# Second window load of each step on GpSimd's queue, the next image's chain some steps earlier, smaller transfers, and the upsampling passes in another order

**Profile.** The page is one execution under the profiler, slowest core; times in us unless marked ns, Lnnn a source line. Parts: engine busy times, 40 slices in busy tenths (PEclk is TensorE's granted clock), DMA queues, the critical chain, the costliest instruction groups (busy, mean ns, idle before and its releaser), DMA issues.

```text
span 552.9 us, 7797 instructions; the slowest of 8 cores (544.9 to 552.9 us)
## 1 busy us (share of the span) xinstructions
PE 484.2 (88%) x2667; PEld 417.5 (75%) x2667; DVE 329.6 (60%) x722; ACT 227.8 (41%) x398; POOL 193.9 (35%) x312
## 2 busy tenths in 40 slices
PE   0399959897999998869977999988899999899996
PEld 0255959887588886758966999987758888689996
DVE  5662547896532366739755365889463152777774
ACT  0421523284320034536672353347343002687673
POOL 8320153566042021683546004466406002242210
PEclk9989978999999999869998599999999999999999
DMA  8640882000110236836954110000010004647842
GB/s 209 195 160 16 255 259 79 2 0 7 47 27 6 76 89 177 249 89 156 287 150 125 52 40 1 0 1 1 23 44 15 5 1 142 175 132 206 211 137 76
DMA packets 43221, 54.19 MB, mean 98 GB/s; under 512 B 8969, under 2 KB 30757, under 8 KB 43183
## 3 DMA queue, kind: packets, MB, share of 16 engines
q1 hardware_dynamic: 34143, 38.16, 23.6%
q0 software_dynamic: 3840, 7.07, 5.1%
q10 hardware_dynamic: 5200, 8.48, 5.1%
HBM read 40.29 MB, written 11.72 MB: 94 GB/s over the span
## 4 chain that ended last, share of the span: by engine, by line
PE 59%; DVE 15%; DMA 9%; POOL 8%; issue 4%; ACT 3%; SPq 2%; POOLq 0%; ACTq 0%; DVEq 0%
PE psum L1679 57%; DMA reg_a<-in_w2T 4%; POOL reg_y L771 2%; DMA agent_scratch<-reg_m 2%; DMA xin<-in_x 2%; DVE reg_f_r L1563 1%; DVE reg_f_r L449 1%; DVE reg_a_r L1481 1%; PE psum L1880 1%; ACT reg_a L903 1%; SPq L490 1%; DVE reg_a L1421 1%; DVE reg_m_r L1481 1%; POOL reg_m L755 1%; POOL reg_y L769 1%
## 5 line engine op out<-in xcount | busy, mean ns | idle before, releaser
L1563 DVE TENSOR_TENSOR reg_f_r<-reg_a,reg_f_r 117x512 fp32r<-117x512 f32 x90 | 65.0, 724 | 55.4 <-ACT reg_f_r L903 54.9
L490 POOL DMA_DIRECT2D reg_a<-grid_scratch x60 | 35.6, 594 | 140.5 <-DVE reg_f_r L1563 71.2
L1114 ACT ACTIVATE reg_y<-psum 128x512 f32<-128x512 f32 x90 | 53.7, 597 | 70.3 <-PE psum L1679 70.3
L1679 PEld LDWEIGHTS psum<-op_dn,reg_y 128*128 128x128 f32 x512 | 70.7, 201 | 6.1 <-DVE reg_y L1598 0.2
L903 ACT ACTIVATE reg_f_r<-reg_a 117x512 fp32r<-117x512 f32 (+1 forms) x102 | 63.5, 624 | 23.2 <-DMA reg_a<-grid_scratch 15.7
L1679 PE MATMUL psum<-reg_f_r,op_up 119*128 119x512 f32 x192 | 63.9, 443 | 9.7 <-DVE reg_f_r L1563 9.2
L1679 PE MATMUL psum<-op_dn,reg_y 128*128 128x117 f32 (+5 forms) x512 | 69.9, 281 | 0.0
L1679 PE MATMUL psum<-reg_a_r,reg_f_r 128*128 128x392 f32 x264 | 65.5, 348 | 4.2 <-DVE reg_a_r L1481 2.8
L1679 PEld LDWEIGHTS psum<-reg_a_r,reg_f_r 128*128 128x128 f32 x264 | 48.8, 192 | 5.6 <-issue 4.4
L799 POOL TENSOR_TENSOR reg_a<-reg_a 128x512 f32<-128x512 f32 x16 | 24.3, 1537 | 67.2 <-ACT reg_a L903 67.2
L1679 PEld LDWEIGHTS psum<-reg_f_r,op_up 119*128 119x128 f32 x192 | 33.2, 200 | 17.0 <-DVE reg_f_r L1563 9.5
(11 more groups left out here) (204 smaller groups left out, 972.0 us busy)
## 6 DMA issues: line engine op xcount, KB each, us to landing
reg_a<-grid_scratch SPq DMA_DIRECT2D x86, 117.0 KB
reg_a<-grid_scratch POOLq DMA_DIRECT2D x42, 117.0 KB, 3.4
xin<-in_x SPq DMA_DIRECT2D x8, 512.0 KB, 6.0
reg_a<-in_x_turned SPq DMA_DIRECT2D x4, 1024.0 KB, 8.5
grid_scratch<-reg_a SPq DMA_DIRECT2D x32, 128.0 KB, 2.9
out<-x SPq DMA_DIRECT2D x16, 256.0 KB
reg_a<-grid_scratch SPq DMA_DIRECT2D x34, 110.0 KB
reg_a<-grid_scratch POOLq DMA_DIRECT2D x18, 110.0 KB, 3.4
```

The lines of the kernel that those rows point to most:

```text
L490: eng.dma_start(raw[0:rows * cols_, g % RAW, CELL * j:CELL * j + CELL], bass.AP(tensor=grid_dram.tensor, offset=cell(pair, k0, l0), ap=ste ...
L1114: act.activation(ypt[:, s % RING, :], psum[:, 6 + s % 2, :], ACT.Prelu, alpha=SLOPE).then_inc(leaky_ready, 1)
L1563: dve.tensor_tensor(win_lo[0:WIN_N, s % 2, :], raw[0:WIN_N, (STEPS * b + s) % RAW, :], win_hi[0:WIN_N, s % 2, :].bitcast(F32), ALU.subtrac ...
L1679: return pe.matmul(out_, lhsT, rhs, start=start, stop=stop, **kw)
```

**Old kernel.**

| what | value |
| --- | --- |
| median of 3 runs | 553.76 us |
| profiled execution: its own time | 554.67 us |
| profiled execution: span of the slowest core | 552.9 us |
| spans of the 8 cores | 544.9 to 552.9 us |
| PE busy (TensorE matmul) | 484.2 us, 88% |
| PEld busy (weight load) | 417.5 us, 75% |
| DVE busy (VectorE) | 329.6 us, 60% |
| ACT busy (ScalarE) | 227.8 us, 41% |
| POOL busy (GpSimd) | 193.9 us, 35% |

**Computes.**

```python
# x: (16, 512, 32, 32) float32
x = x + attention_block(group_norm(x))     # layer 0
x = x + filtered_lrelu(group_norm(x))      # layer 1

def attention_block(x):                    # 8 heads, 49 agents
    q, k, v = ...                          # x @ q_w.T, x @ kv_w.T
    a = adaptive_avg_pool(x, 7); ...       # mixed view of the channels, 3x3 depthwise conv, norm, relu, 1x1 conv
    agg = softmax(a @ k.T * scale) @ v
    out = softmax(q @ a.T * scale) @ agg @ proj_w.T + proj_b
    return relu(out @ enh1_w.T + enh1_b) @ enh2_w.T + enh2_b + out

def filtered_lrelu(x):                     # 12-tap separable filters
    y = upsample_2x(x, up_filter) + bias
    y = clip(leaky_relu(y, 0.2) * sqrt(2), -256, 256)
    return downsample_2x(y, down_filter)
```

**Change tried.**

- The second load of every step goes to GpSimd's queue; `on_pool` and `raw_loads` are gone.
- The next image's chain is done in earlier steps: statistics in step 9 (was 15), the pooled agents in 16 (22), the mixing in 19 (24), the taps from 24 on (28), the 1x1 convolution in 32 (36), the turn of the agents in 41 (43). `next_rows` sums the rows of several regions in one instruction.
- Loads are split: `xT` of the second image comes in 8 transfers over 8 steps, and `x` tiles 2 and 3 in two steps. Two stores of turned blocks come after the first two window loads. The agents' bounce to DRAM has a step of its own.
- `x2_norm(3, ...)` goes from GpSimd (step 9) to VectorE (steps 9 and 10); the second pair's turns start at step 11 (was 10).
- In the first image `w2` is split for tiles 3 and 4 (was 1 and 2), GpSimd subtracts its low part between its `q_norm` calls, and the second half of `xT` is loaded ahead of `clear_borders`.
- `up` does its two passes on the window's high part first, then waits for the low part.

```diff
-LAST_BN_AT, STAT1_AT, NORM1_AT, X2N_AT, TURN1_AT = 1, 2, 3, 9, 10
+LAST_BN_AT, STAT1_AT, NORM1_AT, X2N_AT, TURN1_AT = 1, 2, 3, (9, 10), 11
-STORE1_AT = (19, 20, 22, 23)
+STORE1_AT, EARLY = (20, 21, 23, 24), 2
...
-PW_LOAD_AT, XT_LOAD_AT, OUT_AT, MIX_OUT_AT = RAW + 2, (26, 31), (27, 36), 32
+PW_LOAD_AT, X_LOAD_AT, XT_LOAD_AT, OUT_AT, MIX_OUT_AT, PW_OUT_AT = RAW + 2, (7, 8), 29, (27, 37), 27, 41
+W2_AT = (3, 4)
...
-ROWS_AT, BN_AT = (4, 5, 6, 7, 14, 17, 18), (9, 10, 13, 14)
-STAT_AT, NORM_AT, XN_AT = 15, 16, (26, 28, 30, 32)
-COLS_AT = {17: (0, 1), 18: (2, 3), 19: (4, 5), 20: (6,)}
-POOLED_AT, MIX_AT, CONV_AT, PW_AT, TURN_AT = 22, 24, 28, 36, 43
-NEXT_ROWS_AT = {3: (0,), 4: (1,), 6: (2,), 7: (3,), 9: (4,), 10: (5,), 12: (6,)}
+BN_AT = (5, 6, 7, 8)
+STAT_AT, NORM_AT, XN_AT = 9, 10, (26, 28, 30, 32)
+COLS_AT = {12: (0, 1), 13: (2, 3), 14: (4, 5), 15: (6,)}
+POOLED_AT, MIX_AT, CONV_AT, PW_AT, TURN_AT = 16, 19, 24, 32, 41
+NEXT_ROWS_AT = {0: (0, 1), 4: (2, 3)}
...
@@ SyncE @@
                 load_window(sp, b, s, 0, raw_load)
-                if not on_pool(s):
-                    load_window(sp, b, s, 1, raw_load)
...
+            sp.wait_ge(w_split, 2)
+            load_xT(0, range(NT // 2, NT))
             clear_borders()
-            sp.wait_ge(w_split, 2)
-            load_xT(0, 1)
...
-                for q in range(BLOCKS):
-                    store_block(b, 0, q)
-                for s in range(RAW):
+                store_block(b, 0, 0)
+                store_block(b, 0, 1)
+                for s in range(STEPS):
                     load_windows(b, s)
-                if ahead:
-                    load_x(b + 1, (2, 3))
-                for s in range(RAW, STEPS):
-                    load_windows(b, s)
+                    if s == EARLY - 1:
+                        store_block(b, 0, 2)
+                        store_block(b, 0, 3)
...
+                    if s in X_LOAD_AT:
+                        load_x(b + 1, (2 + X_LOAD_AT.index(s),))
...
+                    if 0 <= s - XT_LOAD_AT < NT:
+                        if s == XT_LOAD_AT:
+                            sp.wait_ge(block_stored[BLOCKS - 1], 32 * (2 * b + 2))
+                        load_xT(b + 1, range(s - XT_LOAD_AT, s - XT_LOAD_AT + 1))
...
@@ GpSimd @@
+            def next_rows(ts):
+
+                plane = xin[:, ts].rearrange("p t (h w) -> p t h w", h=H)
+                for first in range(2):
+                    step = WIN[first + 2][0] - WIN[first][0]
+                    regions = range(first, POOL, 2)
+                    sums = rowsum[:, ts, first:POOL:2, :]
+                    near = [plane[:, :, r:r + step * (len(regions) - 1) + 1:step, :] for r in range(*WIN[first])]
+                    link(pool.tensor_tensor(sums, near[0], near[1], ALU.add))
+                    for rows in near[2:-1]:
+                        link(pool.tensor_tensor(sums, sums, rows, ALU.add))
+                    pool.tensor_tensor(sums, sums, near[-1], ALU.add).then_inc(rows_ready, 1)
...
-                    if step < STEPS and on_pool(step):
+                    if step < STEPS:
                         ring_free(pool, b, step)
                         load_window(pool, b, step, 1, raw_load_pool)
...
@@ ScalarE @@
-                    if b == 0 and n in (1, 2):
+                    if b == 0 and n in W2_AT:
 
                         act.wait_ge(w2_load, 16)
...
@@ TensorE, up(s) @@
-                    pe.wait_ge(win_low, STEPS * b + s + 1)
+                    pe.wait_ge(win_high, STEPS * b + s + 1)
...
-                        ins = mm3(psum[:, 6 + s % 2, cs], high, low, win_hi[rows, s % 2, cs], win_lo[rows, s % 2, cs], True, True)
+                        mm(bank, low, win_hi[rows, s % 2, cs], True, False)
+                        mm(bank, high, win_hi[rows, s % 2, cs], False, False)
+                        if n == 0:
+                            pe.wait_ge(win_low, STEPS * b + s + 1)
+                        ins = mm(bank, high, win_lo[rows, s % 2, cs], False, True)
```

More of the change, by code:

```diff
@@ L387, in build @@
         border_zeroed = sem("border_zeroed")
-        x2n_ready = [sem("x2n_ready_act"), sem("x2n_ready_dve"), sem("x2n_ready_pool")]
+        x2n_ready = [sem("x2n_ready_act"), sem("x2n_ready_dve")]
         turn_made, turn_ready = sem("turn_made"), sem("turn_ready")
@@ L572, in _, with load_xT @@
             agent_bounce(0, first=True)
-            def load_xT(i, half):
-                ns = slice(NT // 2 * half, NT // 2 * half + NT // 2)
-                sp.dma_start(xT[:, ns, :], x_turned[i, ns].rearrange("n p c -> p n c")).then_inc(xT_loaded[half], 16)
+            def load_xT(i, tiles_):
+                ns = slice(tiles_[0], tiles_[-1] + 1)
+                sp.dma_start(xT[:, ns, :], x_turned[i, ns].rearrange("n p c -> p n c"))\
+                    .then_inc(xT_loaded[tiles_[0] // (NT // 2)], 16)
             sp.wait_ge(pe_p1, CT)
-            load_xT(0, 0)
+            load_xT(0, range(NT // 2))
             sp.wait_ge(bias_split, 1)
@@ L653, in image @@
                         load_pw()
-                    if s in XT_LOAD_AT:
-                        sp.wait_ge(block_stored[BLOCKS - 1], 32 * (2 * b + 2))
-                        load_xT(b + 1, XT_LOAD_AT.index(s))
+                    if 0 <= s - XT_LOAD_AT < NT:
+                        if s == XT_LOAD_AT:
+                            sp.wait_ge(block_stored[BLOCKS - 1], 32 * (2 * b + 2))
+                        load_xT(b + 1, range(s - XT_LOAD_AT, s - XT_LOAD_AT + 1))
                     if s == MIX_OUT_AT:
                         mix_bounce(b + 1)
-                if ahead:
-                    agent_bounce(b + 1)
+                    if s == PW_OUT_AT:
+                        agent_bounce(b + 1)
                 store(b, 1, 0)
@@ L797, in x_center @@
                     pool.wait_ge(means_ready, b + 1)
-                    pool.wait_ge(xT_loaded[n // (NT // 2)], 16 * (b + 1))
+                    pool.wait_ge(xT_loaded[n // (NT // 2)], 16 * (1 + b * NT // 2))
                     pool.tensor_tensor(xT[:, n, :], xT[:, n, :], means, ALU.subtract).then_inc(xT_ready, 1)
@@ L828, in image @@
                     x_center(n)
-                if b == 0:
-                    for half in range(2):
+                for n in range(NT - 1):
+                    q_norm(n)
+                    if b == 0 and n in (1, 2):
+                        half = n - 1
                         ks = slice(CT // 2 * half, CT // 2 * half + CT // 2)
@@ L835, in image @@
                                            ALU.subtract).then_inc(w_split, 1)
[L836 to L839, removed]
+                    if 3 <= n < 6:
+                        x_center(n + 1)
+                    if n == 5:
+                        x_center(NT - 1)
                 for k in range(1, NT):
@@ L872, in image @@
                     s = step - LEAD
[L873 to L878, removed]
                     if not ahead:
@@ L881, in image @@
                     if s in NEXT_ROWS_AT:
[L882 to L888, removed]
+                        ts = NEXT_ROWS_AT[s]
+                        pool.wait_ge(x2_ready, NT * b + NT)
+                        for t in ts:
+                            pool.wait_ge(x_loaded[t], 16 * (b + 2))
+                        carry(pool, 0)
+                        next_rows(slice(ts[0], ts[-1] + 1))
                     if s == POOLED_AT:
@@ L1037, in image @@
                         copy(means, psum[:, 4, :]).then_inc(means_ready, 1)
-                    if b == 0 and n in (1, 2):
+                    if b == 0 and n in W2_AT:
                         act.wait_ge(w2_load, 16)
-                        ks = slice(CT // 2 * (n - 1), CT // 2 * n)
+                        at = CT // 2 * W2_AT.index(n)
+                        ks = slice(at, at + CT // 2)
                         copy(flat(w_2T_hl[:, 0, ks]), flat(w2_in[:, ks])).then_inc(w_high, 1)
@@ L1097, in win_copy @@
                     g = STEPS * b + s
-                    act.wait_ge(raw_load[g % RAW], 16 * raw_loads(g, False))
-                    if on_pool(s):
-                        act.wait_ge(raw_load_pool[g % RAW], 16 * raw_loads(g, True))
+                    for loaded in (raw_load, raw_load_pool):
+                        act.wait_ge(loaded[g % RAW], 16 * (g // RAW + 1))
                     if s >= 2:
@@ L1123, in image @@
                         leaky(s + 1)
-                    if s == X2N_AT:
+                    if s == X2N_AT[0]:
                         act.wait_ge(norm1_ready, 2 * b + 2)
@@ L1625, in image @@
                 for s in range(STEPS):
+                    if s in X2N_AT:
+                        if s == X2N_AT[0]:
+                            dve.wait_ge(norm1_ready, 2 * b + 2)
+                            dve.wait_ge(turn_made, 2 * BLOCKS * b + BLOCKS)
+                        x2_norm(3, X2N_AT.index(s))
                     norm_part(s, 0)
@@ L1650, in image @@
                         if 0 in COLS_AT[s]:
```

(20 more changed lines are left out.)

**Outcome.** Run time went down by 3.2%.

The kernel takes 538.83 us after the change (median of 4 runs); beside it, on the same chip, the kernel before took 554.93 us. The ratio is 0.9677, with a 95% interval of 0.9619 to 0.9735: about 18 us faster. The profiled execution took 539.11 us, with a span of 537.4 us on its slowest core.

The account below looks back on a forecast made before the run. The prediction took TensorE to bound the kernel and summed 7 us (score stage), 13 us (loop waits) and 7 us (loop clock) to 27 us, so about 527 us, 8 times in 10 between 515 and 543 us.

Parts of the forecast that it names:

- 7 us in the first image's score stage: First image's scores: 6 us for the w2T wait plus 3 us for the lower clock, less 2 us for xT.
- the loop's term: First image's step loop: 13 us of 17 us of TensorE waits, plus 7 us of 13 us lost to the clock.
- 6 us for the wait: First image's scores: splitting w2 in tiles 3 and 4, after w2T lands, saves 6 us of TensorE's 6.5 us stand.
- 3 for the low clock behind it: First image's scores: 3 us gained from the lower clock in the slices that follow the w2T wait.
- gave 2 back for the later half of xT: First image's scores: 2 us deducted because xT's second half may now land only as GpSimd wants it.
- 13 us of the 17 us of waits: First image's loop: TensorE's waits for low parts, GpSimd's normalized tile and its convolution, 13 of 17 us to be saved.
- 7 us of 13 us of clock loss: First image's loop: clock falls after the holes cost 13 us; 7 us regained, since some holes will remain.
- the chain has more steps of slack: First image's loop: the chain gets more steps of slack, one of the reasons for taking 13 of 17 us of waits.
- The tile's wait of 5.6 us: First image's loop: TensorE waits 5.6 us for the normalized tile GpSimd makes behind its row sums; the tile goes to VectorE.
- the 8.3 us for the low parts: First image's loop: TensorE waits 8.3 us for the windows' low parts; two high passes should cover most of the subtraction.
- The wait for GpSimd's convolution: First image's loop: TensorE waits 3.2 us for GpSimd's convolution, counted among the 17 us of which 13 would be saved.
- The strongest way to the other side: Loop: GpSimd's stops empty the ring, new TensorE holes at lower clock, near 560 us; slower by over 0.5%: 0.04.

**Why the prediction was right, and where its sum was too large.**

The forecast was 527 us (515 to 543), the sum of 7 us in the first image's score stage and 20 us in its step loop. The kernel takes 538.83 us: the direction and both places were right, the loop's term was twice too large.

**The main cause.** Two holes of TensorE were closed, and they bring most of the 18 us. With the split of w2 moved to later tiles alone, the kernel of before took 548.55 us instead of 555.34 (ratio 0.9857): ScalarE no longer waits for the transfer of w2T, which lands at about 77 us, and the score stage shrinks from 72.6 to 67.2 us. With one tile's normalization moved from GpSimd to VectorE alone, it took 548.74 us (ratio 0.9878): TensorE no longer waits behind GpSimd's row sums, and steps 10 to 13 of the loop shrink from 15.3 to 7.3 us. The product of the two ratios is 0.9737, of the 0.9677 that was measured. The second hole has more than one cure: with the tile put back on GpSimd in the kernel after, these steps took 11.8 us, not 15.3, as the row sums now come earlier. So the shares of the loop's edits overlap, and the rest, about 3 us in the loop, is not pinned to one of them. The pass order of `up` has a share in steps 25 to 33: undone, they take 15.4 us instead of 14.2, though the whole then takes 539.33 us, which is no difference that the times show. Moving every second load to GpSimd's queue brings nothing: with a third of them back on SyncE's queue the kernel took 534.46 us.

**The score stage: 7 us forecast, 5.3 measured.** The forecast took 6 us for the wait, 3 for the low clock behind it, and gave 2 back for the later half of xT. On the core of the profile before, the first two have the right size. It waited 6.5 us, until 81.2 us. The clock fell at 77.1 us for 10.2 us; some 4 of them lie inside the wait and cost nothing beyond it, and TensorE works at half clock for the other 6, which costs 3:

```profile
81.25:87.40 6.15, 6.15 (x19) 6.15 (x20) 5.59 (x7) 1.48 (x3) 3.74 (x4) 0.50 0.53 189
```

Both went. Some 2 us did come back, but not through xT. GpSimd's half of the split of w2 now stands between its `q_norm` calls, and while it runs, VectorE's running maximum of the scores takes 2.75 us instead of 0.56. In the profile after, GpSimd's queue:

```profile
92.24 2.83 POOL L840 TENSOR_TENSOR w_2T_hl<-reg_a,w_2T_hl 128x1024 fp32r<-128x1024 f32 x1
```

VectorE's queue in the same profile:

```profile
92.75 2.75 DVE L1404 TENSOR_TENSOR reg_y<-reg_y,reg_a 128x392 f32<-128x392 f32 x1
```

GpSimd's next tile hangs on VectorE's sums behind it, and TensorE waits for that tile, twice, 1.8 us together. What made 7 us of 5.3 is the core: the profile is of the core with the longest wait. The median core waited 5.2 us and worked 3.7 us at half clock, so it gained about 5.2 + 1.8 - 1.8 us.

**The loop: 20 us forecast, 10.2 measured.** The forecast took 13 us of the 17 us of waits and 7 us of 13 us of clock loss. In the median core TensorE's idle time in this loop fell from 15.1 to 6.6 us, 8.5 for the 13. The time at half clock fell from 31 to 24 us, of which TensorE worked 27.6 and 21.4 us; half of the difference is lost time, 3.1 us for the 7.

The step that failed is "the chain has more steps of slack". The tile's wait of 5.6 us and nearly all of the 8.3 us for the low parts did go. The wait for GpSimd's convolution stayed (3.2 us before, 3.3 after, median of the cores), and 14 us at half clock stayed behind it. The diff had it in plain numbers: taps at step 24 and convolution at 32, before at 28 and 36, so eight steps both times. From the mixing it is 13 steps instead of 12. The chain did get shorter, as forecast: from the mixing's end the convolution is ready after 24.9 us instead of 27.1. Its way to the taps takes 7.5 us instead of 11.5, now that no 1 MB transfer stands ahead in the queue, but the taps take 17.5 us instead of 15.6, with four window loads among them instead of three. The steps got shorter as well: TensorE comes to the convolution 21.8 us after the mixing's end instead of 24.0. One more step of distance was 2.2 us less of time, and the wait remained. With the convolution alone put back to step 36, TensorE comes to it after 32.1 us, the wait is gone, the clock holds there, and the loop stage takes 94.2 us instead of 99.0. That is 5 us of the missing 10, and with it the work at half clock falls to 13.4 us, so that the clock term comes out at the 7 us of the forecast.

Another 1.2 us went in steps 0 to 10, which take 22.1 us instead of 20.9, with the clock at half over some 7 us instead of 3 and the DMA queues 97% busy. It is not the queue of the second loads: with a third of them back on SyncE's queue these steps take 22.3 us. With the tile's move alone they take 20.3, and with the old pass order 22.6, so it comes with the earlier loads, statistics and row sums; which of them was not tried. The remaining 3 to 4 us are the forecast's own: it counted waits as if every microsecond of them ended up in the span. With the old pass order TensorE waits 5.6 us for the low parts instead of 0.3, and the loop stage takes only 99.7 us instead of 99.0, in part because the wait at the convolution shrinks by 2 us. How the rest divides is not shown.

**The strongest way to the other side** was that GpSimd's stops would empty the ring of windows and the kernel would end near 560 us. It did not happen: TensorE waits 1.4 us for the high parts in the whole first loop. GpSimd is named for one wait of that loop only, the convolution.

**What to carry to other kernels.**

A chain on one engine beside a loop on another has its length in microseconds, while its place is written in steps: when the steps get shorter, the slack shrinks, so check the distance from the last link to its consumer against the new step time. A hole of TensorE cost its length here and the low clock behind it, but the low clock counts only where TensorE works: don't add the part that lies in the hole (4 of 10.2 us in the score stage). Read a wait on several cores before it goes into a sum (4.2 to 6.5 us for the same wait). Before you move a long GpSimd instruction, look at what VectorE does at its new place. And a gain ahead of a fixed appointment (a convolution that waits for GpSimd) is spent there, until the appointment itself is moved.

**What the runs showed of the hardware.**

VectorE and GpSimd block each other for whole instructions. The plainest case is the score stage of the kernel after: one GpSimd instruction with its inputs in SBUF, from 92.24 to 95.07 us, held an instruction of VectorE with two inputs in SBUF, which began at 92.75 us and ended 0.43 us after GpSimd's; it took 2.75 us instead of 0.56, and so on all eight cores. With the tile's normalization on GpSimd after the row sums had been moved up, two GpSimd instructions over 128x512 fp32 (2.39 us together) held an instruction of VectorE with two inputs in SBUF, of one element per partition, for 2.38 us; in the second image's loop they held the subtraction for a window's low part, 0.68 us otherwise, for 3.0 us on all eight cores. In the kernel before, the same tile ran beside VectorE's clamp in the second image's loop: the clamp took 1.51 us instead of 0.41, and the two GpSimd instructions 1.8 and 1.9 us instead of 1.2 each, so both sides lost. The Trainium skill says of the first two cases on the page "SBUF — State Buffer", section "SBUF: two separate sides", that a VectorE instruction with two inputs in SBUF and a GpSimd instruction that reads SBUF need the same pair of ports, and that the one that starts first has it for the whole instruction. The 2.75 us of this case's trace agree; the 2.38 and 3.0 us go further, as they span two GpSimd instructions in a row.
